# The last two chunks of a unit's W inverse moved behind the next unit's W transform, and the units written out

## What was changed

The W inverse is split. Chunks 0 to 14 stay at the end of the unit. Chunks 15 and 16 run on TensorE between the next unit's W transform and its H transform; their copies and joins stand in ScalarE's and VectorE's programs between the copies of these two transforms, and their stores behind the next unit's first weight load in SyncE's. The H transform's wait for the joined chunks moves from its first tile to its fourth (the first three use banks that chunks 15 and 16 don't). The last unit does all 17 chunks at its end. All loops over units go away: the program has all 16 units written out, with constants where there were registers, and the last unit no longer loads and folds an input for a unit that doesn't exist. The diff, cut to its core:

```diff
+TAIL = range(NCHUNK - 2, NCHUNK)
...
+            def store(u, k):
+                sp.wait_ge(rows_ready, u * NCHUNK + (k + 1 + DRAINED))
+                for h0, n, at in chunk_rows(k):
+                    dst = out[u % n_img:u % n_img + 1, h0:h0 + n, :, (u // n_img) * CB:(u // n_img + 1) * CB]
+                    sp.dma_start(dst.rearrange("a h w c -> w (a h) c"),
+                                 rows_out[k % RING][:, at:at + n, :]).then_inc(stored[k % RING], 16)
...
-            with sp.Fori(0, n_unit) as u:
-                image, chan = sp.snap(u % n_img), sp.snap((u // n_img) * CB)
-                following = sp.snap((u + 1) % n_unit)
-                image1, chan1 = sp.snap(following % n_img), sp.snap((following // n_img) * CB)
-                block_of = sp.snap(u // n_img)
+            for u in range(n_unit):
+                block_of = u // n_img
                 load_weights(block_of)
+                if u:
+                    for k in TAIL:
+                        store(u - 1, k)
                 sp.wait_ge(w_ready, u * NLAYER + 1)
-                load_weights(sp.snap(n_blk + block_of))
+                load_weights(n_blk + block_of)
                 sp.wait_ge(b_done, u * N_B + N_B)
-                for g in range(len(LOADS)):
-                    load(g, image1, chan1)
+                if u + 1 < n_unit:
+                    for g in range(len(LOADS)):
+                        load(g, (u + 1) % n_img, ((u + 1) // n_img) * CB)
...
-                for k in range(NCHUNK):
-                    sp.wait_ge(rows_ready, u * NCHUNK + (k + 1 + DRAINED))
-                    for h0, n, at in chunk_rows(k):
-                        dst = out[bass.ds(image, 1), h0:h0 + n, :, bass.ds(chan, CB)]
-                        sp.dma_start(dst.rearrange("a h w c -> w (a h) c"),
-                                     rows_out[k % RING][:, at:at + n, :]).then_inc(stored[k % RING], 16)
+                for k in range(NCHUNK if u + 1 == n_unit else TAIL[0]):
+                    store(u, k)
...
-            with pool.Fori(0, n_unit // UNROLL) as turn:
-                for i_unit in range(UNROLL):
-                    u = Unit(turn, i_unit)
...
+            for u in range(n_unit):
...
+                    if 0 <= s - FOLD_AT < NCHUNK and u + 1 < n_unit:
+                        fold(pool, s - FOLD_AT, u + 1)
...
-            def forward(u):
+            def w_transform(u):
                 pe.wait_ge(x_ready, (u + 1) * NCHUNK)
                 for j in range(N_A):
                     if j == 2:
@@ -501,13 +486,16 @@
                     for i in range(4):
                         last = mm(a_bank(j)[:, i * P:(i + 1) * P], X[:, 4 * j + i, :], mat["dft_w"], start=True, stop=True)
                     last.then_inc(a_done, 1)
-                pe.wait_ge(rows_ready, u * NCHUNK + DRAINED)
+
+            def h_transform(u):
                 pe.wait_ge(a_taken, u * N_A + N_A)
                 for j in range(N_B):
+                    if j == 3:
+                        pe.wait_ge(rows_ready, u * NCHUNK + DRAINED)
...
-                for k in range(NCHUNK):
+
+            def rows(u, chunks):
+                for k in chunks:
                     if k >= 3:
                         pe.wait_ge(rows_ready, u * NCHUNK + (k - 2 + DRAINED))
                     even, odds = d_banks(k)
...
-            with pe.Fori(0, n_unit // UNROLL) as turn:
-                for i_unit in range(UNROLL):
-                    u = Unit(turn, i_unit)
-                    forward(u)
-                    layers(u)
-                    inverse(u)
+            for u in range(n_unit):
+                w_transform(u)
+                if u:
+                    rows(u - 1, TAIL)
+                h_transform(u)
+                layers(u)
+                inverse(u)
+                rows(u, range(NCHUNK if u + 1 == n_unit else TAIL[0]))
...
-            with act.Fori(0, n_unit // UNROLL) as turn:
-                for i_unit in range(UNROLL):
-                    u = Unit(turn, i_unit)
...
+            def odd_rows(u, chunks):
+                for k in chunks:
+                    act.wait_ge(d_done, u * NCHUNK + (k + 1))
+                    if k >= 2:
+                        act.wait_ge(rows_ready, u * NCHUNK + (k - 1 + DRAINED))
+                    s = 1 if k == 0 else 0
+                    copy(odd[k % 2][:, s:4, :], d_banks(k)[1][:, s * CB:4 * CB].rearrange("p (h c) -> p h c", c=CB)).then_inc(odd_ready, 1)
+
+            for u in range(n_unit):
+                for j in range(N_A):
+                    act.wait_ge(a_lower, u * N_A + (j + 1))
+                    taken = a_bank(j)[0:NSUM].rearrange("p (c k) -> p k c", k=P)
+                    copy(T4[0:NSUM, :, 0, 4 * j:4 * j + 4], taken[:, 0:KW, :])
+                    copy(T4[0:NSUM, 2:KW, 1, 4 * j:4 * j + 4], taken[:, KW:P, :]).then_inc(a_taken, 1)
+                if u:
+                    odd_rows(u - 1, TAIL[:-1])
+                for j in range(N_B):
+                    if b_engine(j) == 0:
+                        act.wait_ge(b_done, u * N_B + (j + 1))
+                        take_b(copy, j, 0)
+                for r in range(4):
+                    act.wait_ge(stored[r], u * STORES[r] + 1)
+                layers(u)
+                if u + 1 < n_unit:
                     act.wait_ge(x_ready, (u + 2) * NCHUNK)
-                    for q in range(N_TT):
-                        if t_engine(q) == 0:
-                            act.wait_ge(t_done, u * N_TT + (q + 1))
-                            take_turn(copy, q, 0)
-                    for j in range(0, N_C, 2):
-                        act.wait_ge(c_done, u * N_C + (j + 1))
-                        take_c(copy, j, 0)
-                    for k in range(NCHUNK - 1):
-                        act.wait_ge(d_done, u * NCHUNK + (k + 1))
-                        if k >= 2:
-                            act.wait_ge(rows_ready, u * NCHUNK + (k - 1 + DRAINED))
-                        s = 1 if k == 0 else 0
-                        copy(odd[k % 2][:, s:4, :], d_banks(k)[1][:, s * CB:4 * CB].rearrange("p (h c) -> p h c", c=CB)).then_inc(odd_ready, 1)
+                for q in range(N_TT):
+                    if t_engine(q) == 0:
+                        act.wait_ge(t_done, u * N_TT + (q + 1))
+                        take_turn(copy, q, 0)
+                for j in range(0, N_C, 2):
+                    act.wait_ge(c_done, u * N_C + (j + 1))
+                    take_c(copy, j, 0)
+                odd_rows(u, range(NCHUNK - 1 if u + 1 == n_unit else TAIL[0]))
...
+            def join_rows(u, chunks):
+                for k in chunks:
+                    if k < NCHUNK - 1:
+                        dve.wait_ge(odd_ready, u * (NCHUNK - 1) + (k + 1))
+                    else:
+                        dve.wait_ge(d_done, u * NCHUNK + NCHUNK)
+
...
-            with dve.Fori(0, n_unit // UNROLL) as turn:
-                for i_unit in range(UNROLL):
-                    u = Unit(turn, i_unit)
...
+            for u in range(n_unit):
...
+                if u:
+                    join_rows(u - 1, TAIL)
...
+                join_rows(u, range(NCHUNK if u + 1 == n_unit else TAIL[0]))
...
```

More of the change, by code:

```diff
@@ L63 @@
 PREPARE_AT = (4, 6)
[L66 to L82, removed]
 def first_tile(s):
@@ L363, in load @@
                 h0, n = LOADS[g]
-                src = x[bass.ds(image, 1), h0:h0 + n, :, bass.ds(chan, CB)]
+                src = x[image:image + 1, h0:h0 + n, :, chan:chan + CB]
                 sp.dma_start(landing[:, h0:h0 + n, :],
@@ L368, in load_weights @@
             def load_weights(index):
-                sp.dma_start(w_in[:, :, :], w[bass.ds(index, 1)].rearrange("a p t o -> p (a t) o")).then_inc(weights_loaded, 16)
-                sp.dma_start(par_in[:, :], par[bass.ds(index, 1)].rearrange("a p o -> p (a o)")).then_inc(weights_loaded, 16)
+                sp.dma_start(w_in[:, :, :], w[index:index + 1].rearrange("a p t o -> p (a t) o")).then_inc(weights_loaded, 16)
+                sp.dma_start(par_in[:, :], par[index:index + 1].rearrange("a p o -> p (a o)")).then_inc(weights_loaded, 16)
+            def store(u, k):
[4 more added lines that the diff above has]
+                                 rows_out[k % RING][:, at:at + n, :]).then_inc(stored[k % RING], 16)
             for g in range(len(LOADS)):
@@ L374, in _ @@
             sp.dma_start(const[:, :], consts).then_inc(const_loaded, 16)
-            with sp.Fori(0, n_unit) as u:
-                image, chan = sp.snap(u % n_img), sp.snap((u // n_img) * CB)
-                following = sp.snap((u + 1) % n_unit)
-                image1, chan1 = sp.snap(following % n_img), sp.snap((following // n_img) * CB)
-                block_of = sp.snap(u // n_img)
+            for u in range(n_unit):
+                block_of = u // n_img
                 load_weights(block_of)
+                if u:
+                    for k in TAIL:
+                        store(u - 1, k)
```

(133 more changed lines are left out.)

## The computation

```python
for w1, b1, w2, b2 in layers_0_to_2:                    # complex layers
    f = rfft2(x, axes=(1, 2)).reshape(B, H, W // 2 + 1, 8, 96)   # 8 blocks of 96 channels
    o1 = relu_on_re_and_im(complex_einsum("bhfni,nio->bhfno", f, w1) + b1)
    o2 = complex_einsum("bhfno,noi->bhfni", o1, w2) + b2
    x = irfft2(softshrink(o2.re) + 1j * softshrink(o2.im)) + x
# layer 3: a Hartley transform, real weights
f = fft2(x); h = (f.re - f.im)[:, :, :W // 2 + 1]
o = softshrink(relu(h @ w1 + b1) @ w2 + b2)
x = ifft2(o, s=(H, W)).re + x
```

## Baseline

| what | before |
|---|---|
| time, median of 3 | 5298.26 us |
| the profiled execution: its own time, its span | 5297.84 us, 5295.9 us |
| TensorE matmuls busy | 5137.3 us (97%) |
| VectorE busy | 3227.0 us (61%) |
| GpSimd busy | 2749.1 us (52%) |
| ScalarE busy | 1877.8 us (35%) |
| share of the chain that ended last: TensorE | 96% |
| ... of it the layers' matmuls (L525) | 58% |
| ... W transform (L502) | 7% |
| ... W inverse (L731 and L729) | 6% |

### One profiled run, no edit

One profiled execution on the slowest core, in us unless ns is written; L12 is line 12 of the kernel. 1 busy time (PEld: TensorE's weight loads), 2 busy tenths in 40 slices (PEclk: granted clock), 3 DMA queues, 4 the chain that ended last, 5 costly groups with the idle time before them and its releaser, 6 DMA issues.

```text
span 5295.9 us, 123771 instructions
## 1 busy us (share of the span) xinstructions
PE 5137.3 (97%) x45296; PEld 3199.9 (60%) x45296; DVE 3227.0 (61%) x5565; ACT 1877.8 (35%) x3570; POOL 2749.1 (52%) x2166
## 2 busy tenths in 40 slices
PE   6999999999999999999999999999999999999999
PEld 4565565755657466575665756657566575664755
DVE  5575655656566565665655656566565655656556
ACT  2242332424325243242432424324243342433424
POOL 3826628265381753817438174481744717347183
PEclk9999999999999999999999999999999999999999
DMA  4022140221402214022140321403123130231403
GB/s 109 14 70 53 26 103 14 70 53 26 106 11 70 53 26 106 12 74 48 32 100 13 75 45 35 97 15 87 31 49 83 23 93 17 62 70 26 102 5 73
DMA packets 599838, 288.18 MB, mean 54 GB/s; under 512 B 567920, under 2 KB 574576, under 8 KB 599280
## 3 DMA queue, kind: packets, MB, share of 16 engines
q1 hardware_dynamic: 599280, 280.38, 23.0%
HBM read 128.53 MB, written 100.66 MB: 43 GB/s over the span
## 4 chain that ended last, share of the span: by engine, by line
PE 96%; DVE 2%; issue 1%; ACT 1%; DMA 0%; SPq 0%; POOL 0%; DVEq 0%; ACTq 0%; POOLq 0%
PE bank L525 58%; PE bank L502 7%; PE bank L717 6%; PE bank L516 4%; PE bank L646 4%; PE bank L652 4%; PE bank L731 3%; PE bank L729 3%; PE bank L706 3%; PE bank L519 2%; DVE S L816 1%; DVE S L814 1%; ACT O L772 0%; DMA T<-x 0%; DVE S L314 0%
## 5 line engine op out<-in xcount | busy, mean ns | idle before, releaser
L525 PE MATMUL bank<-S,M 64*64 64x512 f32 (+2 forms) x15552 | 1820.3, 550 | 59.5 <-DVE S L816 29.2
L525 PE MATMUL bank<-O,M 64*64 64x512 f32 (+2 forms) x15552 | 1814.4, 550 | 1.6
L814 DVE SCALAR_TENSOR_TENSOR S<-bank,prm,S 128x512 f32<-128x512 f32 (+1 forms) x1152 | 852.0, 740 | 1321.9 <-PE bank L525 1321.9
L772 ACT ACTIVATE O<-bank,prm 128x512 f32<-128x512 f32 (+1 forms) x1296 | 791.2, 645 | 2282.4 <-PE bank L525 2257.9
L525 PEld LDWEIGHTS bank<-S,M 64*64 64x64 f32 x15552 | 849.3, 132 | 882.3 <-issue 771.2
L525 PEld LDWEIGHTS bank<-O,M 64*64 64x64 f32 x15552 | 854.7, 132 | 690.4 <-issue 577.1
L454 POOL TENSOR_SCALAR S<-S,prm 128x1024 f32<-128x1024 f32 (+2 forms) x432 | 1116.1, 2584 | 0.1
L816 DVE SCALAR_TENSOR_TENSOR S<-bank,prm,S 128x512 f32<-128x512 f32 (+1 forms) x1152 | 858.6, 745 | 40.6
L450 POOL TENSOR_TENSOR mark<-const 1x1 f32<-1x1 f32 x432 | 79.8, 185 | 1244.6 <-PE bank L525 1244.6
L457 POOL TENSOR_SCALAR S<-S,prm 128x512 f32<-128x512 f32 x384 | 596.1, 1552 | 0.0
L425 POOL TENSOR_TENSOR w_in<-w_in,const 128x768 f32<-128x768 f32 x16 | 23.5, 1466 | 1081.6 <-DMA par_in<-par 1081.6
(11 more groups left out here) (68 smaller groups left out, 4627.3 us busy)
## 6 DMA issues: line engine op xcount, KB each, us to landing
T<-x SPq DMA_DIRECT2D x68, 768.0 KB, 8.9
T<-x SPq DMA_DIRECT2D x34, 1536.0 KB, 14.1
out<-ring_own SPq DMA_DIRECT2D x256, 192.0 KB, 3.2
out<-O SPq DMA_DIRECT2D x240, 192.0 KB, 3.0
ring_own<-S SPq DMA_DIRECT2D x336, 128.0 KB, 2.4
w_in<-w SPq DMA_DIRECT2D x48, 384.0 KB, 2.9
ring_own<-S SPq DMA_DIRECT2D x48, 112.0 KB, 2.3
out<-O SPq DMA_DIRECT2D x16, 144.0 KB, 2.2
```

Of the source, the lines that this page charges most:

```text
L525: return mm(o[c * NB:(c + 1) * NB], m[r * NB:(r + 1) * NB, col:col + NB], v[r * NB:(r + 1) * NB], start=start, stop=stop)
L772: act.activation(O1[s % 2][0:rows, t, 0:n], mix_bank(t)[0:rows, 0:n], ACT.Relu, bias=bias).then_inc(o1_ready, 1)
L814: dve.scalar_tensor_tensor(v, y, q[0:rows, hi:hi + 1], v, ALU.max, ALU.add).then_inc(upper_added, 1)
```

## Expected

TensorE, busy 97% of the span, was taken to bound the kernel where the change acts. 5298.3 less 22.5 (boundaries) less 5.2 (loop's turn) gave 5270.6, predicted as 5271 us, range 5265 to 5281.

## On the chip

Change in run time: -0.37%.

The changed kernel takes 5278.73 us (median of 6 runs, 5277.38 to 5280.49) against 5298.52 us of the kernel before beside it: a ratio of 0.9963, 95% interval 0.995 to 0.9976. That is faster by 19.8 us. The point forecast was 5271 us with 5265 to 5281 as its range, so the measured time lies in the range, 7.7 us above the point.

The account below looks back on a forecast made before the run.

Parts of the forecast that it names:

- The sum at a boundary: TensorE between W and H transforms: 1.49 us of moved matmuls fill the 1.5 us wait, 15 times, saving 22.5 us.
- this meeting: W transform's tile 2, 1.49 us earlier, would start at 368.85; VectorE ended chunk 14 at 368.88: almost no wait.
- The copies: ScalarE and VectorE, after the W transform's copies: 1.9 us of work, covered by 2.7 us before H's fourth tile.
- The feared chain: Joins between VectorE's copies delay H's fourth tile and copies some 2 us a boundary, 30 us: about 5301; slower: chance 0.02.
- The loop's turn: TensorE's 3.73 us idle and the W transform behind it (23.11 instead of 21.63 us) go away: 5.2 us saved.

## Afterwards

### Why the prediction was right, and 8 us too low

**Main cause.** The kernel is faster because TensorE's wait of 1.54 us between a unit's W transform and its H transform is filled with the matmuls of two W-inverse chunks that stood elsewhere on TensorE before. The wait fell from 24.7 us in all to 1.5. With this move alone, in the old loop, the kernel took 5280.2 us against 5298.3, which is 18.1 us of the 19.8; with the units written out and no move it took 5298.0 us.

**The sum at a boundary held, less 0.09 us.** The prediction took 15 times 1.5 us, 22.5 in all. The trace shows 15 times 1.40, 21.0 us: 0.06 us of the wait remains, and the W transform takes 21.72 us instead of 21.63, because its third tile, now 1.49 us nearer to chunk 14, waits for that chunk's join. The prediction had seen this meeting and called it almost no wait.

**The copies did hide.** The prediction held that the odd copy, two joins and the last row fit ahead of the H transform's fourth tile. They end 1.2 us before it would start (392.81 against 393.97), and the H transform waits for VectorE nowhere. The feared chain, in which the joins hold that tile by 2 us, did not come.

**The loop's turn held.** Predicted 5.2 us, measured 5.4. The idle time of 3.73 us at the turn is gone, and so is the slow W transform behind it. What made that one slow shows in the kernel before, in its stretches around the turn (us; length, busy time and instructions of PE, PEld, DVE, ACT and POOL; granted clock, DMA share, GB/s):

```profile
2660.00:2664.50 4.50, 1.28 (x6) 0.72 (x4) 2.38 (x6) 0.89 (x2) 0.00 (x0) 1.00 1.01 250
2664.60:2668.00 3.40, 2.99 (x14) 3.00 (x15) 0.77 (x2) 1.36 (x2) 0.00 (x0) 0.50 1.07 263
2668.00:2680.00 12.00, 12.00 (x109) 12.00 (x109) 9.99 (x26) 8.36 (x26) 3.61 (x4) 1.00 0.36 101
```

TensorE's last matmul ahead of the turn ends at 2661.28 and the next one starts at 2665.01; the granted clock is 0.50 from 2664.6 to 2668.0, for 3.4 us. The kernel with the move alone, which keeps the turn, has the same there: 3.7 us of idle time and a granted clock of 0.50 for 3.4 us. The changed kernel and the one with the units written out and no move have neither. What the idle time of 3.73 us at the turn consists of wasn't shown: no run here takes the turn apart.

**The step that failed: nothing was put down for the layers.** The prediction left the rest of the program at its old time, as if writing the units out changed only the turn. The layers became 7.4 us longer in all (4177.9 to 4185.3 us), which is nearly the whole gap between 5270.6 and 5278.7. That the time still fell into the range is luck in part: the range reached 10 us above the point, but the prediction named no term that could take them. With the move alone the layers took 4178.0 us, so nothing of the loss belongs to the move by itself; with the units written out and no move they took 4182.8 us. The loss has two parts:

- 0.15 us in each of 16 units, 2.4 us. With constants in place of registers, TensorE's two waits in the first layer for copies that are long done became an instruction of their own behind the wait that really blocks: at the first start the trace has one semaphore instruction before the change (27.92 us after the H transform's start) and two after it (27.92 and 28.03 us). The second is passed only after the release, and costs 0.11 us at each of two starts, while the later layers win a little. With the blocking wait put last, the starts came 0.11 us earlier and an undisturbed unit's layers took 261.05 us, as good as the 261.11 before.
- 5.0 us in five units, in which one transfer in the Hartley layer came late. It is the last of three that GpSimd needs for one group's difference, and TensorE needs that difference. It has next to no slack: where GpSimd started 0.3 us late, the unit already lost 0.16 us.
  - Two of the five units lost 2.6 us by TensorE's instructions, which come in the 16 KB packets of q8: 371 packets and 6.08 MB in the changed kernel, and 13 and 14 packets more with 3532 and 3624 instructions more. The written-out program has fewer instructions per unit (5933 in the trace, against 6273 before, 348 of them register operations), and 371 packets instead of 394. They fall on other places of a unit: before the change the nearest ones came 227 or 242 us after the H transform's start, and in these two units one comes at 233.9 and 234.0 us, 0.7 and 0.8 us after the transfer's issue. The transfer was issued in time but took 3.3 and 3.4 us to land instead of 2.4, and TensorE waited 1.1 and 1.2 us for GpSimd. Two kernels whose units are alike and whose packets were shifted against each other took 5337.6 and 5357.8 us, and 17.3 us of the difference lay in the layers: the slower one has a packet of TensorE's on that transfer in eight units, the faster one in none. With the units written out and no move, the packets of the two units fell elsewhere, and these units lost nothing.
  - The other three units lost 2.4 us, the same with and without the move. In two of them the transfer was issued in time and landed 0.7 us late, beside a packet of another instruction queue, which no run moved; in the third it was issued 0.3 us late. Their cause stays open.

For the engine that fetches, the traces show no loss by a packet alone: before the change the packets fell 227 us after the start of the H transform in the even units and 242 us in the odd ones, and in 15 of 16 units the layers took 261.11 us all the same. The 1.2 and 1.4 us that the two units with a TensorE packet on the transfer lost came by another way, through the data transfer that the packet met.

### What to carry to other kernels

Where the critical engine waits for the copies of its own last results, look for independent work of a neighbouring stage that is as long as the wait, and check both of its ends: what waits for it earlier now (here 0.09 us) and what has to be done after it (here 1.2 us to spare). When a loop is written out, read the old trace for waits whose transfer has little slack and for starts behind a blocking wait: instruction packets and wait instructions shift, and 7.4 us of losses stood against 5.4 us gained at the turn. Put the wait that blocks last, and keep the ones that are surely satisfied ahead of it.

### What was not expected of the hardware

- A single 16 KB packet of TensorE's instructions, 0.9 to 1.8 us long, held up a data transfer on the critical path: it landed 3.3 to 4.2 us after its issue instead of 2.4 to 2.5. Moving these packets by 92 instructions changed the kernel by 20.2 us, 17.3 us of them in the layers.
- A satisfied wait is not free behind a blocking one: 0.11 us. And 211 satisfied waits placed among a unit's W-inverse matmuls made it 4.06 us longer (41.74 to 45.80 us).
- Short idle times can cost twice: in four of the eight hit units of the slower shifted kernel the wait on the late difference was followed by a granted clock of 0.50 for 3.4 to 6.8 us; unit 4's layers took 266.1 us instead of 261.3. In these four units TensorE had waited 1.5 to 2.0 us, in the other four 1.1 to 1.4 us.
